# Two cross attentions of a four-layer block: one streamed form for both, later sequences prepared four ahead, stack rows loaded in two halves

### Which function is being tuned?

```python
x = x + L0_xattn(ln(x), ctx, ...);  x = x + L0_ffn(ln(x), ...)
x = x + L1_xattn(ln(x), ctx, ...);  x = x + L1_ffn(ln(x), ...)
x = x + L2_xattn(ln(x), ctx, ...);  x = x + L2_ffn(ln(x), ...)
x = x + L3_xattn(ln(x), ctx, ...);  x = x + L3_ffn(ln(x), ...)

# inside L2_xattn, between a self attention (y) and a relu FFN:
qh, kh, vh = heads(y @ wq.T + bq), heads(ctx @ wk.T + bk), heads(ctx @ wv.T + bv)
a  = softmax(qh @ kh.T / sqrt(16))          # 8 sequences, 8 heads, 256 x 256
y  = y + concat(a @ vh) @ wo.T + bo
# L3_xattn: the same with 16 heads of 8 channels, and scores of masked keys set to -1e4
```

### Which lines change?

`stage_first_cross_attention` is removed and L2 uses `stage_cross_attention` too, with a ring of three stacks, which ScalarE clears during the self attention. In `stage_cross_attention`, for both layers, sequences 2 and 3 are prepared before the stream, sequence s + 4 in slot s, and the rows of a stack are loaded in two halves of the heads, each with a semaphore of its own. The semaphores of layer 1 are cleared and given back too.

```diff
 def stage_self_attention(k):
+    stacks(k, "L2", 99, 8 * L, 3, k.layer2)
...
+            @block.scalar
+            def _(act):
+                for at in range(6):
+                    clear(k, act, "L2", at % 2, at // 2)
...
-def stage_first_cross_attention(k, tag, H, stream):
-    ...
 def stage_cross_attention(k, tag, H, stream, norm, masked, cleared):
-    if H > 8:
-        PREPARED = {0: {2: (1, 3), 3: (5, 7)}, 1: {4: (5, 8)}, 2: {5: (5, 8)}, 3: {6: (5, 8)}, 4: {7: (5, 8)}}
-        STACKED = {1: 1, 3: 2, 5: 3}
-    else:
-        PREPARED = {0: {2: (0, 1), 3: (2, 3)}, 1: {4: (2, 3), 5: (4, 6)}, 2: {6: (3, 6)}, 3: {7: (3, 6)}}
-        STACKED = {1: 1, 2: 2, 4: 3}
-    MISC, PROJECTED = [], {}
+    PREPARED = {s: {s + 4: (HB - 3, HB) if H > 8 else (2, 4)} for s in range(B - 4)}
+    STACKED = {2: 2, 4: 3}
+    MISC, PROJECTED = [(kind, b, 0) for b in (2, 3) for kind in "qk"], {}
...
-        def rows_in(eng, m, side):
+        def rows_in(eng, m, half):
             r = m % RING
+            for side in range(2):
+                rows_of_side(eng, m, half, side)
+
+        def rows_of_side(eng, m, half, side):
+            r, mine = m % RING, slice(half * H // 8, (half + 1) * H // 8)
             for slot, first, count in RUNS[side]:
...
-                eng.dma_start(dst, src).then_inc(stacked[r], 16)
+                eng.dma_start(dst[:, mine, :], src[:, mine, :]).then_inc((stacked, stacked_b)[half][r], 16)
...  # to_stack
-                    for side in range(2):
-                        rows_in(sp, m, side)
+                    for half in range(2):
+                        rows_in(sp, m, half)
...  # sync, before the slots
+                to_stack(1)
...  # gpsimd, before the slots
+                split(2)
+                split(3)
...  # vector, before the slots; tensor the same, after turned(j)
+                for b in (2, 3):
+                    queries(b)
+                    keys(b)
...  # scalar, before the slots
+                for b in (2, 3):
+                    high(b)
+                for at in range(cleared, 2 * RING):
+                    clear(k, act, tag, at % 2, at // 2)
+                for b in (2, 3):
+                    middle(b)
...  # scalar, in the slots
-                        if s == 0 and h == 1:
-                            for at in range(cleared, 2 * RING):
-                                clear(k, act, tag, at % 2, at // 2)
...
-                            for b in PREPARED.get(s - 1, {}) if s >= 2 else ():
+                            for b in PREPARED.get(s - 1, {}):
                                 middle(b)
...
                                 high(b)
-                                if s == 0:
-                                    middle(b)
...  # tensor, in the slots
+                            if h == HB and s % 2 == 0:
+                                pe.wait_ge(stacked_b[s // 2 % RING], (s // 2 // RING + 1) * 16 * 6)
...
 def stage_attention_8(k):
-    stage_first_cross_attention(k, "L2", 8, k.y)
+    stage_cross_attention(k, "L2", 8, k.y, False, False, 6)
...
-            if name in ("layer2",):
+            if name in ("layer1", "layer2",):
                 k.retire_semaphores(made)
```

More of the change, by code:

```diff
@@ L1679, in bf16_parts @@
     return parts
-def stage_first_cross_attention(k, tag, H, stream):
[L1695 to L1806, removed]
-                            else:
-                                ts(qk[s][:, L:2 * L], k.bank[s][:, L:2 * L], w[f"{tag}_bk"][:, 0:1], None, ALU.add).then_inc(qk_r, 1)
-                        for s in range(S):
-                            v.wait_ge(v_ps, i * S + s + 1)
-                            ins = tt(all_v[:, bass.ds((i * S + s) * T2, T2), :], k.bank[4 + s][:, 0:L].rearrange("p (t d) -> p t d", t=T2),
-                                     w[f"{tag}_bv"][:].unsqueeze(1).to_broadcast([P, T2, P]), ALU.add)
-                            ins.then_inc(v_r, 1)
-                        for s in range(S):
-                            v.wait_ge(part_r[0], i * S + s + 1)
-                            tt(rest[s][:], qk[s][:], part(i * S + s, 0), ALU.subtract).then_inc(rest_r, 1)
-                        for s in range(S):
-                            v.wait_ge(part_r[1], i * S + s + 1)
-                            tt(part(i * S + s, 2), rest[s][:], part(i * S + s, 1), ALU.subtract).then_inc(part_r[2], 1)
-                @block.tensor
-                def _(pe):
-                    pe.wait_ge(ctx_in, 16)
-                    for i in range(B // S):
-                        for s in range(S):
-                            b = i * S + s
-                            pe.wait_ge(v_r, b + 1)
-                            nc.tensor.matmul(k.bank[s][:, 0:L], w[f"{tag}_wq"][:], flat(xnT[:, b * T2:(b + 1) * T2, :]), start=True, stop=True)
-                            nc.tensor.matmul(k.bank[s][:, L:2 * L], w[f"{tag}_wk"][:], ctxT[:, b, :], start=True, stop=True).then_inc(qk_ps, 1)
-                        for s in range(S):
-                            for j in range(T2):
-                                ins = nc.tensor.matmul(k.bank[4 + s][:, j * P:(j + 1) * P], ctxT[:, i * S + s, j * P:(j + 1) * P], w[f"{tag}_wv"][:], start=True, stop=True)
-                            ins.then_inc(v_ps, 1)
-        nmax, nrest, nparts = sb("nmax", [P, 2 * H]), sb("nrest", [P, 2 * HB]), sb("nparts", [P, NB, 2 * HB], BF16)
-        nT = [sb(f"nT_{half}", [6 * HB, P], BF16) for half in "ab"]
-        prob = sb("prob", [P, 2, L], c=NP)
-        out32, rden, o, oT = sb("out32", [P, G, L]), sb("rden", [P, H], c=1)[0], sb("o", [P, T2, P], c=1)[0], sb("oT", [P, L], c=1)[0]
-        nwrote = each("nwrote", RING)
-        nrow = [each("nrow_a", RING), each("nrow_b", RING)]
-        s_ps, mx_r, np_r, nt_ps, nt_r, e_ps, ex_r, pv_ps, o_ev = (sem(n) for n in (
-            "s_ps", "max", "nparts", "nT_ps", "nT", "e_ps", "exp", "pv_ps", "out32"))
-        out_ps, o_r, oT_r, done, val_r = sem("out_ps"), sem("o"), sem("oT"), sem("done"), sem("val")
[L1845 to L1850, removed]
-        def have(eng, semaphore, value):
-            if not isinstance(value, int) or value > 0:
-                eng.wait_ge(semaphore, value)
-        def new_parts(v, order, b, c, half):
-            c, src = c % RING, nmax[c % RING][:, half * 2 * HB:(half + 1) * 2 * HB]
-            v.wait_ge(mx_r, b * H + (half + 1) * HB)
-            order.mark(cp(nparts[c][:, 0, :], src))
-            order.settle()
-            order.mark(tt(nrest[c][:], src, nparts[c][:, 0, :], ALU.subtract))
-            order.settle()
-            order.mark(cp(nparts[c][:, 1, :], nrest[c][:]))
-            order.settle()
-            tt(nparts[c][:, 2, :], nrest[c][:], nparts[c][:, 1, :], ALU.subtract).then_inc(np_r, 1)
-        def maxima_rows(v, b, c, half):
-            v.wait_ge(nt_ps, b * 2 + half + 1)
-            cp(nT[half][c % RING][:], k.bank[B_MAX][:].bitcast(BF16)[0:6 * HB, 0:P]).then_inc(nt_r, 1)
-        def divide(v, order, b, c, j):
-            v.wait_ge(out_ps, b * OUT + j + 1)
-            heads = k.bank[B_OUT][:, 0:G * P].rearrange("p (h c) -> p h c", c=32)
-            order.mark(nc.vector.reciprocal(rden[:], heads[:, :, 0]))
-            order.settle()
-            tt(o[:, j, :].rearrange("p (h d) -> p h d", h=H), heads[:, :, 1:1 + D], rden[:].unsqueeze(2).to_broadcast([P, H, D]), ALU.mult).then_inc(o_r, 1)
-        def vector_slot(v, order, i, s, e, out):
-            for h in range(H):
-                if e is not None and h == LATE:
-                    maxima_rows(v, number(i, e), e, 1)
-                if s is not None:
-                    b = number(i, s)
-                    v.wait_ge(s_ps, b * H + h + 1)
-                    nc.vector.tensor_reduce(nmax[s % RING][:, 2 * h:2 * h + 2], k.bank[BS[h % 2]][:].rearrange("p (t l) -> p t l", t=2), AX.X, ALU.max, negate=True).then_inc(mx_r, 1)
-                    if h == HB - 1:
-                        new_parts(v, order, b, s, 0)
-                    if h == HB + 1:
-                        maxima_rows(v, b, s, 0)
-                if out is not None:
-                    b = number(i, out)
-                    if h == slot_steps[0]:
-                        divide(v, order, b, out, 0)
-                    if h == slot_steps[1]:
-                        v.wait_ge(o_r, b * 2 + 1)
-                        divide(v, order, b, out, 1)
-                    if h == slot_steps[3]:
-                        v.wait_ge(out_ps, b * OUT + 4)
-                        xs = stream[:, bass.ds(b * T2, T2), :]
-                        tt(xs, xs, k.bank[B_OUT][:, L:2 * L].rearrange("p (t d) -> p t d", t=T2), ALU.add).then_inc(done, 1)
-            if s is not None:
-                new_parts(v, order, number(i, s), s, 1)
-        def gather(act, b, c, g):
-            act.wait_ge(pv_ps, b * G + g + 1)
-            nc.scalar.copy(out32[c % RING][:, g, :], k.bank[BV[g % 2]][:, 0:L]).then_inc(o_ev, 1)
-        def scalar_slot(act, i, s, e, out):
-            for h in range(H):
```

(143 more changed lines are left out.)

### Where does the old version spend its time?

One profiled execution on the slowest core, in us unless ns is written; L12 is line 12 of the kernel. 1 busy time (PEld: TensorE's weight loads), 2 busy tenths in 40 slices (PEclk: granted clock), 3 DMA queues, 4 the chain that ended last, 5 costly groups with the idle time before them and its releaser, 6 DMA issues. The chain is left out here.

```text
span 1461.9 us, 20917 instructions
## 1 busy us (share of the span) xinstructions
PE 1106.2 (76%) x6671; PEld 815.9 (56%) x6674; DVE 1022.6 (70%) x2656; ACT 644.9 (44%) x1490; POOL 632.5 (43%) x764
## 2 busy tenths in 40 slices
PE   3773589999998699999336848235866848799997
PEld 3551356777776577888233525223533436588886
DVE  3547737666667798999856853636645559999987
ACT  1335557666664343443033533233544625354543
POOL 1210127666678395666330016401110057566664
PEclk9896689999999699999677979658887958899999
DMA  4150000000000011111072200145344011101112
GB/s 142 59 202 0 30 1 1 1 2 1 2 1 2 1 48 46 51 44 51 1 209 95 87 1 1 32 71 75 66 64 62 3 58 51 36 30 51 35 32 65
DMA packets 54219, 66.05 MB, mean 45 GB/s; under 512 B 8270, under 2 KB 35739, under 8 KB 54072
## 3 DMA queue, kind: packets, MB, share of 16 engines
q1 hardware_dynamic: 53256, 64.63, 16.8%
q10 hardware_dynamic: 864, 0.20, 0.1%
HBM read 53.49 MB, written 11.32 MB: 44 GB/s over the span
## 5 line engine op out<-in xcount | busy, mean ns | idle before, releaser
L1238 POOL CAST e_h_high<-e_h 128x512 fp32r<-128x512 f32 x288 | 255.8, 919 | 156.0 <-ACT e_h L1413 153.3
L1304 DVE TENSOR_TENSOR e_h_low<-e_h,e_h_high 128x512 fp32r<-128x512 f32 x288 | 253.8, 938 | 22.1 <-POOL e_h_high L1238 14.3
L1413 ACT ACTIVATE e_h<-bank,w_L_b 128x512 f32<-128x512 f32 x160 | 108.6, 691 | 116.8 <-PE bank L1437 116.8
L1022 ACT ACTIVATE ca_prob<-ca_sm,ca_mx 128x128 f32<-128x128 f32 (+1 forms) x256 | 113.6, 448 | 58.0 <-DVE ca_mx L950 57.9
L2351 DVE TENSOR_REDUCE L_nmax<-bank 128x2 f32<-128x512 f32 x128 | 82.7, 680 | 61.0 <-PE bank L2544 60.6
L894 POOL TENSOR_SCALAR ca_prob<-ca_prob,ca_rden 128x128 f32<-128x128 f32 x128 | 77.6, 606 | 105.7 <-DVE ca_rden L960 105.7
L1413 ACT ACTIVATE e_h<-bank 128x512 f32<-128x512 f32 x128 | 76.1, 600 | 101.6 <-PE bank L1437 94.1
L895 POOL TENSOR_SCALAR ca_prob<-ca_prob,ca_rden 128x256 f32<-128x256 f32 x128 | 118.5, 926 | 0.0
L1435 PE MATMUL bank<-e_x_high,e_first_high 128*128 128x512 f32 x288 | 115.3, 400 | 1.9 <-ACT e_h L1413 1.9
L1436 PE MATMUL bank<-e_x_low,e_first_high 128*128 128x512 f32 x288 | 114.6, 398 | 0.0
L1437 PE MATMUL bank<-e_x_high,e_first_low 128*128 128x512 f32 x288 | 114.4, 397 | 0.0
(11 more groups left out here) (401 smaller groups left out, 2504.8 us busy)
## 6 DMA issues: line engine op xcount, KB each, us to landing
e_gate_row<-e_gate_rows SPq DMA_DIRECT2D x64, 256.0 KB, 3.2
L_stack<-L_parts SPq DMA_DIRECT2D x24, 256.0 KB, 3.5
e_raw<-in_L_W SPq DMA_DIRECT2D x20, 256.0 KB, 3.6
L_qs<-L_stack SPq DMA_DIRECT2D x8, 396.0 KB
L_ks<-L_stack SPq DMA_DIRECT2D x8, 396.0 KB
L_parts_of_pairs<-L_parts SPq DMA_DIRECT2D x24, 128.0 KB, 2.1
e_raw<-in_L_up_w SPq DMA_DIRECT2D x8, 256.0 KB, 6.4
e_raw<-in_L_down_w SPq DMA_DIRECT2D x8, 256.0 KB, 6.6
```

Source lines behind the costliest of these rows:

```text
L1022: ins = nc.scalar.activation(prob[r][:, o, a:b], sm[u % NSM][:, o, a:b], ACT.Exp, bias=mx[r][:, o, j:j + 1], scale=1.0, accum_out=den[r][: ...
L1238: nc.gpsimd.tensor_copy(h_high[n % 2][:, c, :], h[n % 2][:, c, :]).then_inc(high_r, 1)
L1304: nc.vector.tensor_tensor(h_low[n % 2][:, c, :], h[n % 2][:, c, :], as_f32(h_high[n % 2][:, c, :]), ALU.subtract).then_inc(low_r, 1)
L1413: nc.scalar.activation(h[n % 2][:, c, :], k.bank[UPS[(4 * n + c) % NU]][:], act_fn, bias=w["L3_b1"][:, u:u + 1] if bias else 0.0).then_inc ...
```

### How fast was the old version?

| | |
|---|---|
| median of 3 runs | 1461.08 us (1456.77 to 1461.83) |
| the profiled execution | 1463.65 us |
| its span | 1461.9 us |
| granted TensorE clock, mean | 0.875 |
| busy: PE, DVE | 1106.2 us (76%), 1022.6 us (70%) |
| busy: ACT, POOL | 644.9 us (44%), 632.5 us (43%) |
| DMA | 66.05 MB, mean 45 GB/s |

### Faster or slower?

Run time went down by 1.2%.

The changed kernel takes 1443.12 us, the median of four runs (1441.5 to 1446.16). The ratio to the kernel before is 0.9876, with a 95% interval from 0.9847 to 0.9905: 1.2% faster, 18 us. The forecast was 1413 us, with 1398 to 1432 as its range, so the way was right and the gain was well under half of the one forecast.

A forecast was written before the change was run, and what follows sets the result against it. The prediction took late stack transfers to stall L3's stream at each new pair, and preparing all eight sequences first to delay L2. 33 + 5 + 17 - 5 - 2 = 48 us gained, so 1413 us, 8 in 10 between 1398 and 1432.

The forecast's parts named there:

- The three gaps of L3, 34.8 us, go nearly whole, 33 us: VectorE's idle time at the heads of L3's slots 2, 4 and 6, awaiting stack transfers; 33 of 34.8 us to go.
- the way to end slower: In L2's short slots stacks and small maxima transfers queue, 6 us or more per slot; L3 keeps its gaps; about 1475 us.
- The wait before slot 0 of L3 shrinks by 5: VectorE's 19.81 us idle before L3's slot 0 falls by 5 us, as only half the stack rows must land.
- L2's first reduce comes 17 earlier: With one pair and half its rows needed first, L2's first reduce moves from 773.4 to near 757 us, 17 less.
- L2's slots give 5 back: L2's 9.6 us slots regain projections (two 0.5 us VectorE operations in four slots) and near-full queue load; 5 us lost.
- One more barrier with clears costs 2: The added barrier, with its clears, was put at a cost of 2 us.

### Why was the prediction right in its direction and wrong in its size?

The main cause of the outcome: the gaps at the heads of L3's even slots went, as forecast, but TensorE met the same transfers a few heads later. The 1.6 MB of stack rows were now loaded during the slots, and the 6 KB transfers with the negated row maxima, without which the second pass over the scores (E) can't go on, landed only behind them. TensorE's waits for transfers in L3's stream were 35.4 us before the change and 32.0 after it. When each half of the rows was held back until the maxima had landed, and the expert weights were loaded earlier, the kernel took 1413.3 us and L3's stream was 28.8 us shorter; moving the weights alone did nothing to the stream (186.2 us beside 185.7). That those 1413.3 us are the figure of the forecast is luck: L2's slots still cost 19.8 us more than before the change there, and L3's stream gives 39.8. Of the forecast's 48 us, L3's stream lacks 22.0 and L2's slots another 14.0; L2's first reduce gave 5.6 more than was forecast.

Point by point, in the terms of the forecast's sum:

- "The three gaps of L3, 34.8 us, go nearly whole, 33 us": L3's stream gained 11.0 us. This is the step that failed. The forecast asked whether a half stack (0.8 MB at 100 GB/s, 8 us) arrives before its own reader, and it did; it didn't ask who else waits for the transfer engines in that time. The danger that large and small transfers queue behind one another was named, but for L2 and as the way to end slower. It came true in L3, with waits of 11.0 and 10.7 us in slots 3 and 5; with the rows of these two pairs left out both went and the stream was 20.9 us shorter.
- Part of the 11.0 us isn't the waits: those fell by 3.4 us (35.4 - 32.0). In the same stretch TensorE's busy time fell from 137.5 to 132.5 us, at a granted clock of 0.86 before and 0.90 after, and two sequences less are prepared in the slots; the parts of these two were not taken apart.
- "The wait before slot 0 of L3 shrinks by 5": from L2's last y to L3's first reduce it is 5.9 less. TensorE's wait itself fell from 18.0 to 5.9 us, as the work that was added there lay inside it and cost nothing. That the halves of the stack brought the 5.9 was argued; no run tried them alone.
- "L2's first reduce comes 17 earlier": 22.6 earlier, at 752.2 us. That preparing all eight sequences first was the wait came true; the forecast put the preparation that remains at 27 us from the last y, and it took 20.8.
- "L2's slots give 5 back": they gave 19.0, the second term that was mis-sized. The forecast counted eight projection results of about 0.5 us for VectorE; four bias additions of 0.69 us, which came into the slots with them (6.5 us together), it left out. TensorE's busy time in this stretch rose from 68.8 to 76.4 us, and its waits from 18.1 to 30.0, those for the maxima alone from 1.1 to 9.1 and those of the value product for ScalarE from 5.0 to 10.8. The forecast didn't see that the maxima were now issued by ScalarE, 0.73 us for each transfer and four of them in each slot, where SP had done it before. With two more issues in each half, 0.86 us together, L2's stream got 13.0 us longer, nearly all that was added. Turning the order of the issue and of the exponential didn't help (107.8 beside 106.7 us), nor did other heads for the projections (110.2 us). How much L2 would gain with another engine at the issue wasn't tried, so the share of it in the 19.0 us stays open.
- "One more barrier with clears costs 2": the stretch up to the third layer's first norm, which holds it, got 1.4 us longer. That mark lay between 697.4 and 700.8 us in the runs with the same code up to there, so the 2 us are neither shown nor refuted.

### What carries over to other kernels?

When a load is moved out of a gap and under running work, list every transfer that the running work waits for, however small, and ask whether it will be issued behind the load; an arrival in time for the load's own reader is only half the question. A large prefetch is best cut into pieces and each piece issued when the small, urgent transfer has landed: with the same bytes that took 28.8 us out of a stretch of 185.7. And the engine that issues a transfer pays for it, 0.73 us for each of the small ones here: before a form is taken over into a stage with shorter slots, add up what its issues cost there.

### What did the runs show of the hardware?

Two transfers of 6 KB, issued on ScalarE's queue while 1.67 MB of SP's were under way, were used 13.3 us after their issue, and 3.9 us with about half as much ahead of them, whose issue had ended 2.7 us before theirs began. For the first 8 us none of their packets began, while SP's queue kept the transfer engines 98.6% busy. One megabyte of weights issued by SP at the same time as the small ones held them up by about 1.5 us only, and the same megabyte issued 4.9 us ahead of them, without the rows, caused no wait. Two queues were not two ways past the rows that had been issued earlier. Whether the rows hold others up by their bytes or by their form (twelve transfers of 64 to 192 KB) wasn't tried. The Trainium skill, "DMA: Bandwidth & Descriptors", section "Queues, rings and completion order", says that each DMA engine goes round robin between the queues that have work for it, packet by packet. By that rule one would expect the small transfers to pass most of the rows; the trace does not agree with that, with 13.3 us from issue to use, and the measurement decides. Why they don't pass is not shown by these runs.

In L2 a transfer issue cost ScalarE 0.73 us where it wrote the maxima into the stack and 0.43 us (0.86 for two) where it wrote as many rows flat to DRAM; SP's row transfers in L3 took about 0.35 us each (1.05 for three).
